# Attention over a sorted graph: head terms of the nodes kept in SBUF, and two gathered tiles in 32 groups brought by single-row transfers

**Trace summary.** The page is one execution under the profiler, slowest core; times in us unless marked ns, Lnnn a source line. Parts: engine busy times, 40 slices in busy tenths (PEclk is TensorE's granted clock), DMA queues, the critical chain, the costliest instruction groups (busy, mean ns, idle before and its releaser), DMA issues.

```text
span 7982.5 us, 202329 instructions
## 1 busy us (share of the span) xinstructions
PE 7030.2 (88%) x33441; PEld 5958.2 (75%) x33442; DVE 4970.5 (62%) x26902; ACT 1542.4 (19%) x6270; POOL 5828.9 (73%) x6174
## 2 busy tenths in 40 slices
PE   6888888888899999999989999999998999999998
PEld 5777777777677777777777777777777777777777
DVE  6877777777655555555555555555555555555555
ACT  3333333333411111111111111111111111111112
POOL 5777777777477777777757777777775777777776
PEclk6555555555555555555555555555555555555555
DMA  5444444444344444444434444444444444444443
GB/s 155 132 132 132 131 132 132 131 131 132 100 117 116 117 117 116 117 117 116 116 120 117 117 116 116 116 117 116 116 116 121 117 116 117 116 116 116 117 116 108
DMA packets 494033, 961.16 MB, mean 120 GB/s; under 512 B 210216, under 2 KB 274888, under 8 KB 492524
## 3 DMA queue, kind: packets, MB, share of 16 engines
q0 software_dynamic: 293376, 801.50, 35.2%
q1 hardware_dynamic: 164284, 136.58, 5.8%
q10 hardware_dynamic: 35156, 12.72, 0.7%
HBM read 919.55 MB, written 30.72 MB: 119 GB/s over the span
## 4 chain that ended last, share of the span: by engine, by line
POOL 31%; issue 24%; PE 15%; ACTq 13%; DMA 7%; DVE 6%; ACT 2%; DVEq 2%; POOLq 1%; SPq 0%
POOL G L803 30%; ACTq L1040 10%; PE ps L1826 4%; DMA G<-gat_rows,idx 2%; DMA G<-mp_rows,idx 2%; PE ps L1916 2%; PE ps L1788 2%; PE ps L1926 2%; ACTq L1039 2%; PE ps L1823 1%; ACTq L1037 1%; PE ps L1815 1%; DMA acc<-in_src 1%; ACT awin L1027 1%; POOL acc L803 1%
## 5 line engine op out<-in xcount | busy, mean ns | idle before, releaser
L803 POOL DMA_INDIRECT G<-mp_rows,idx x4116 | 3890.8, 945 | 1390.0 <-issue 1198.8
L1916 PE MATMUL ps<-awin,ring 32*128 32x128 f32 x9384 | 2407.4, 434 | 386.7 <-DVE ring L1592 357.8
L1916 PEld LDWEIGHTS ps<-awin,ring 32*128 32x128 f32 x9384 | 2083.2, 323 | 494.5 <-issue 272.2
L1926 PEld LDWEIGHTS ps<-selw,G 128*128 128x128 f32 x8232 | 1834.0, 328 | 393.4 <-issue 393.4
L1608 DVE TENSOR_TENSOR pen<-ps,G 128x512 f32<-128x512 f32 x1029 | 711.8, 692 | 2074.4 <-DMA G<-mp_rows,idx 1904.2
L1926 PE MATMUL ps<-selw,G 128*128 128x32 f32 x8232 | 1972.4, 404 | 0.0
L803 POOL DMA_INDIRECT G<-gat_rows,idx x1564 | 1488.7, 952 | 499.1 <-issue 440.7
L901 ACT COPY idx<-idx_all 128x4 int32 (+1 forms) x1568 | 299.7, 192 | 4638.0 <-issue 4638.0
L1619 DVE SCALAR_TENSOR_TENSOR junk<-pen,ps 128x128 f32<-128x128 f32 x4692 | 1047.7, 269 | 0.1
L1592 DVE TENSOR_TENSOR ring<-ring,ps 32x512 f32<-32x512 bf16 x1173 | 783.1, 668 | 0.0
L1826 PE MATMUL ps<-sel,weighted 128*128 128x32 f32 x3128 | 748.8, 404 | 0.0
(11 more groups left out here) (203 smaller groups left out, 6825.2 us busy)
## 6 DMA issues: line engine op xcount, KB each, us to landing
acc<-mp_rows SPq DMA_DIRECT2D x9216, 1.0 KB
acc<-mp_rows ACTq DMA_DIRECT2D x9216, 1.0 KB
G<-mp_rows,idx POOLq DMA_INDIRECT x4116
ring<-rel_dst SPq DMA_DIRECT2D x98, 512.0 KB
ring<-rel_dst SPq DMA_DIRECT2D x294, 128.0 KB
G<-gat_rows,idx POOLq DMA_INDIRECT x1564
mp_rows<-acc SPq DMA_DIRECT2D x36, 512.0 KB, 3.0
acc<-mp_rows,idx POOLq DMA_INDIRECT x432
```

Source lines behind the costliest of these rows:

```text
L803: pool.indirect_dma_start(out=to[:, t, :], out_offset=None, in_=table, in_offset=bass.IndirectOffsetOnAxis(ap=idx[:, T * u + t:T * u + t + ...
L1916: i = mm(PS[off % 2][:, D * t:D * t + D], selT[0:W, off % 4, P * t:P * t + P], awin[:, off % 4, :], start=True, stop=True)
L1926: i = mm(PS[2 + off % 2][:, 0:W], slot(k0, off)[:, t, 0:D], selw[:, off % 4, W * t:W * t + W], start=(t == 0), stop=(t == T - 1))
```

**Timings so far.**

- time, median of 3: 7978.22 us
- profiled execution: 7984.24 us, span 7982.5 us
- TensorE matmul busy: 7030.2 us (88%)
- TensorE weight load busy: 5958.2 us (75%)
- VectorE busy: 4970.5 us (62%)
- ScalarE busy: 1542.4 us (19%)
- GpSimd busy: 5828.9 us (73%)
- gathers in the attention stage: 1564, 1488.7 us busy
- gathers in the three layers: 4548, 4299.2 us busy
- mean granted TensorE clock: 0.511

**Task.**

```python
xh = (x @ W).reshape(-1, H, C)
alpha = (xh[dst] * a_i).sum(-1) + (xh[src] * a_j).sum(-1)
alpha = leaky_relu(alpha, 0.2)
amax = segment_max(alpha, dst)
ex = exp(alpha - amax[dst])
alpha = ex / (segment_sum(ex, dst) + 1e-16)
out = segment_sum(xh[src] * alpha[..., None], dst)
x = layernorm(x + out)
for l in range(3):            # h is emb, batch-normalised for l > 0
    hk = relu(concat([h[dst], h[src]]) @ linA_w[l].T + linA_b[l])
    w = sigmoid(hk @ linB_w[l].T + linB_b[l])
    prop = segment_sum(w * h[src], dst)
    emb = relu(concat([h, prop]) @ lin_w[l].T + lin_b[l])
x = layernorm(x + emb @ final_w.T + final_b)
```

**Patch.** The head terms `SI` of all node ranges that start at a multiple of eight are brought to SBUF once, 8 transfers by SyncE, are transposed by TensorE and copied by ScalarE into `siw` (columns of `xT`). A group's window starts at its smallest destination rounded down to a multiple of eight. Per group VectorE copies one column of `siw` at a register's address into `sm`, and adds the same column to the maximum; the transfer per group is gone. In groups 21 and (from the second body on) 5 of every 32, GpSimd gathers three tiles, and SyncE brings the fourth by 128 transfers of one row, into buffers of their own. The attention loops of all engines are 32 groups long. Several semaphores of VectorE's small steps are merged into one.

```diff
+AL = 8
+GAT_FAR = {21: 0}
+GAT_NEAR = {5: 1}
+    PH = W // AL
+    NW8 = -(-N // W)
+    BASEMASK = (1 << (N - 1).bit_length()) - AL
...
+        sirows = selT[:, :, GE // 2:GE].rearrange("p c (b r) -> p c b r", b=2)
+        siw = xT[:, 0:NW8 * W].rearrange("p (a c e) -> p c a e", c=PH, e=AL)[:, :, :, 0]
+        siP = [PS[6 + k][:, 0:2 * NW8].rearrange("p (c a) -> p c a", c=2) for k in range(2)]
+        gat_lone = [weighted[:, 2:4, :].rearrange("p a c -> p (a c)").rearrange("p (t c) -> p t c", t=T),
+                    ring[:, 4:8, TW:2 * TW]]
+        gat_ids = awin[0:1, :, :].rearrange("p a c -> p (a c)").bitcast(I32)
...
 # SyncE
+            for c in range(PH):
+                for b, (lo, hi) in enumerate(((0, P), (P, NW8))):
+                    sp.dma_start(sirows[0:hi - lo, c, b, :],
+                                 SI[AL * H * c + P * lo:AL * H * c + P * hi, :]
+                                 .rearrange("(a r) o -> a (r o)", r=P)).then_inc(si_in, 16)
...
-            def gat_window(k0, off, start):
-                if reached(k0, off, 4):
-                    sp.wait_ge(gat["rhs"], k0 + (off - 3))
-                sp.dma_start(sm[:, off % 4, 0, 0:1], SI[bass.ds(start * H, W * H), :]).then_inc(win_in[off % 4], 16)
+            def gat_eight_rows(n, part):
+                lo = ROWS * part
+                sp.load(sp_rows, gat_ids[:, P * n + lo:P * n + lo + ROWS])
+                for m, reg in enumerate(sp_rows):
+                    node = sp.snap(reg, min_val=0, max_val=N - 1)
+                    sp.dma_start(gat_lone[n][lo + m:lo + m + 1, T - 1, :], T0[bass.ds(node, 1), :]).then_inc(gat_rows_in[n], 16)
...
+            def gat_lone_rows(k0, off):
+                if off == 0:
+                    if reached(k0, off, 1):
+                        gat_eight_rows(GAT_NEAR[5], 15)
+                    if not (isinstance(k0, int) and k0 == LAST):
+                        gat_fetch_ids(GAT_FAR[21], k0, 21)
+                elif off <= 16:
+                    if off == 1:
+                        gat_slot_and_ids(k0, off, 21 - V, 16)
+                    gat_eight_rows(GAT_FAR[21], off - 1)
+                    if off == 16:
+                        gat_fetch_ids(GAT_NEAR[5], k0, 5 + V)
+                else:
+                    if off == 17:
+                        gat_slot_and_ids(k0, off, 5, 32)
+                    gat_eight_rows(GAT_NEAR[5], off - 17)
...
 # GpSimd
-            with pool.Fori(1, NG // U - 1) as turn:
-                k0 = turn * U
-                for off in range(U):
-                    gather(T0, Grows[:, off % U, :, :], T, off, k0, (gat["R"], k0 + (off - U + 1)))
+            def gat_gather(k0, off):
+                tiles = T if lane(0, k0, off) is None else T - 1
+                freed = (gat["R"], k0 + (off - U + 1)) if reached(k0, off, U) else None
+                gather(T0, slot(0, k0, off), tiles, off, k0, freed)
+            for off in range(V):
+                gat_gather(0, off)
+            with pool.Fori(1, BODIES) as turn:
+                for off in range(V):
+                    gat_gather(turn * V, off)
...
 # ScalarE
+            for k in range(2):
+                act.wait_ge(siw_ps, k + 1)
+                nc.scalar.copy(siw[:, 2 * k:2 * k + 2, :], siP[k]).then_inc(siw_kept, 1)
...
 # VectorE
+            then(v.tensor_single_scalar(baseI[0:QP, :], baseI[0:QP, :], BASEMASK, ALU.bitwise_and))
...
             def gat_mxs(k0, off, done=gat):
-                m, w = mx[:, off % 4, :], off % 4
-                dve.wait_ge(*done["window"](0, k0, off))
+                m, si = mx[:, off % 4, :], xT[:, bass.ds(base[off], 1)]
                 dve.wait_ge(done["mx"], k0 + (off + 1))
-                v.tensor_tensor(m[:, 1:2], m[:, 0:1], sm[:, w, 0, 0:1], ALU.add).then_inc(done["mxs"], 1)
+                v.tensor_copy(sm[:, off % 4, 0, 0:1], si).then_inc(done["mxs"], 1)
+                v.tensor_tensor(m[:, 1:2], m[:, 0:1], si, ALU.add).then_inc(done["mxs"], 1)
...
-            load_bases(0, 0, U)
-            for off in range(U):
-                gat_step(0, off)
-            with dve.Fori(1, NG // U - 1) as turn:
-                k0 = turn * U
-                load_bases(k0, -U, U)
-                for off in range(U):
-                    gat_step(k0, off)
+            def gat_eight(k0, lo):
+                load_bases(k0, lo - U if reached(k0, lo, 1) else 0, lo + U)
+                for off in range(lo, lo + U):
+                    gat_step(k0, off, V)
+            for lo in range(0, V, U):
+                gat_eight(0, lo)
+            with dve.Fori(1, BODIES) as turn:
+                for lo in range(0, V, U):
+                    gat_eight(turn * V, lo)
...
 # TensorE
+            pe.wait_ge(si_in, 16 * 2 * PH)
+            for c in range(PH):
+                for b, (lo, hi) in enumerate(((0, P), (P, NW8))):
+                    i = tr(siP[c // 2][:, c % 2, lo:hi], sirows[0:hi - lo, c, b, :], ident[0:hi - lo, 0:hi - lo])
+                if c % 2:
+                    i.then_inc(siw_ps, 1)
```

More of the change, by code:

```diff
@@ L49 @@
 PREP_CONST = PREP_ABLK + 13
-PREP_REL = PREP_CONST + 5
+PREP_REL = PREP_CONST + 7
 PREP_REL16 = PREP_REL + 1
@@ L144, in gnn_kernel @@
     PADDST = 16 * N
+    PH = W // AL
+    NW8 = -(-N // W)
+    BASEMASK = (1 << (N - 1).bit_length()) - AL
+    assert P == W * H and 2 * NW8 <= 512 and P < NW8 <= 2 * P and NW8 * W <= NP and (NW8 + 1) * P <= NA * H
     NONE16 = 255.0
@@ L326, in gnn_kernel @@
         si_out = sem("si_out")
+        si_in = sem("si_in")
+        siw_ps = sem("siw_ps")
+        siw_kept = sem("siw_kept")
         idx_ready = sem("idx_ready")
@@ L332, in gnn_kernel @@
         act_ids_in = sem("act_ids_in")
+        gat_rows_in = [sem(f"gat_rows_in{n}") for n in range(len(GAT_FAR) + len(GAT_NEAR))]
         sp_ids_in = sem("sp_ids_in")
-        win_in = [sem(f"win_in{n}") for n in range(4)]
         offs_in = [sem(f"offs_in{n}") for n in range(2)]
         gat_sems = {name: sem(f"gat_{name}") for name in (
-                    "selT sel pen sjT mx dg mxs ma hi r1 mid r2 e8s den den4 rhs e8 mnew dd mkept ex ex4 "
-                    "ee R nd tt acc").split()}
@@ L340, in gnn_kernel @@
-        gat_sems["al"] = [sem(f"gat_al{n}") for n in range(4)]
+                    "selT sel pen sjT mx dg mxs tops e8s den den4 rhs e8 mnew dd mkept ex ex4 "
+                    "ee R nd tt acc al").split()}
         mp_sems = {name: sem(f"mp_{name}") for name in (
                     "selT sel hwin win awin hk hidden part logit gate selw agg acc").split()}
-        def rows_landed(stage, k0, off):
-            whole = 64 * (NG // U - (off % U == U - 1))
-            return gathered[off % U], 8 * k0 + (stage * whole + 64 * (off // U + 1))
@@ L349, in window_landed @@
-        def window_landed(stage, k0, off):
-            whole = 16 * (NG // 4 - (off % 4 == 3))
-            return win_in[off % 4], 4 * k0 + (stage * whole + 16 * (off // 4 + 1))
         def offsets_landed(stage, k0, off):
             return offs_in[off // 4 % 2], 2 * k0 + (stage * 2 * NG + 16 * (off // U + 1))
[L358 to L362, removed]
@@ L364, in slot, with lanes, lane @@
-        def slot(k0, off):
-            return Grows[:, off % U, :, :] if lane(k0, off) is None else lone[:, lane(k0, off), :, :]
-        def gathers_landed(stage, k0, off):
-            if stage == 0 or off % U not in NEAR:
-                return rows_landed(stage, k0, off)
-            earlier = 8 * NG + (stage - 1) * (7 * BODIES * V + 64)
+        def lanes(stage):
+            return (FAR, NEAR) if stage > 0 else (GAT_FAR, GAT_NEAR)
+        def lane(stage, k0, off):
+            far, near = lanes(stage)
+            if off % V in far:
+                return far[off % V]
+            return near.get(off % V) if not (isinstance(k0, int) and k0 == 0) else None
@@ new lines, in slot @@
+        def slot(stage, k0, off):
+            n = lane(stage, k0, off)
+            if n is None:
+                return Grows[:, off % U, :, :]
+            return lone[:, n, :, :] if stage > 0 else gat_lone[n]
+        def gathers_landed(stage, k0, off):
+            u = off % U
+            whole, short = 64 * (NG // U - (u == U - 1)), 7 * BODIES * V + 64
+            earlier = sum(short if u in lanes(s)[1] else whole for s in range(stage))
+            if u not in lanes(stage)[1]:
+                return gathered[u], 8 * k0 + (earlier + 64 * (off // U + 1))
@@ L373, in gathers_landed @@
             so_far = (0, 48, 112, 160, 224)[off // U + 1] + 16
             if isinstance(k0, int):
-                return gathered[off % U], earlier + so_far + 7 * k0
-            return gathered[off % U], 7 * k0 + (earlier + so_far)
+                return gathered[u], earlier + so_far + 7 * k0
+            return gathered[u], 7 * k0 + (earlier + so_far)
         def single_rows_landed(stage, k0, off):
-            n, l = lane(k0, off), stage - 1
+            n, l = lane(stage, k0, off), stage - 1
@@ L381, in single_rows_landed @@
```

(147 more changed lines are left out.)

8 lines of the change are left out of this document (4 added, 4 removed).

**Effect.** The edit hardly moved the run time (-0.39%).

The changed kernel took 7949.81 us (median of 8 runs, 7945.54 to 7952.39); the kernel before, beside it, 7981.0 us (8 runs, 7975.97 to 7985.91). The ratio is 0.9961, 95% interval 0.995 to 0.9971: 31 us, 0.4%, faster.

The account below looks back on a forecast made before the run. The prediction took GpSimd's gathers, 1.25 us each, to bound the attention stage. From 7978 us it took 29 us for 23 gathers and added 1 us for a stall: 7950 us, range 7936 to 7966.

Parts of the forecast that it names:

- GpSimd sets the pace of the attention stage: Attention stage: gathers 1.25 us apart on GpSimd, four per group of 512 edges, 5.00 us a group; TensorE waits for rows.
- 23 gathers: Attention loop on GpSimd: 12 full bodies lose two gathers each, except one kept in the first, 2 x 12 - 1 = 23.
- The term: Attention stage, GpSimd: 23 gathers taken away at 1.25 us each save 29 us.
- a fall of 28 us: Whole kernel: 7978 - 29 + 1 = 7950 us, chance of faster 0.80.
- the extra copy: VectorE, attention groups: at most 0.194 us each, 15.5 us per 80 groups; 390 us in all, under GpSimd's 394 us.
- Longer loops: VectorE in the attention stage: loop turns four times rarer give back some of the 56.7 us lost at them.
- 5 us of delay: Kernel start: eight loads, eight transposes and two copies before VectorE's chain, which began at 78.0 us, cost some 5 us.
- the 1 us kept for a stall: Start, GpSimd: eight groups of buffers, 40 us, should prevent a stall; 1 us is kept for it.
- 256 rows per 32 groups: SyncE in the attention stage: gains 256 single rows per 32 groups, loses its window transfers; no time given.
- The strongest rival that the forecast named: Attention stage: VectorE becomes the bound, 5.05 us a group, 391 groups cost 20 us more, 7998 us; slower overall had 0.06.

**Why the prediction was right.**

- Main cause. The forecast was that GpSimd sets the pace of the attention stage with 1.25 us per gather, and that each gather taken away gives that back. It held: the 24 gathers that left GpSimd's queue are the cause of the 31 us. (The row that it was read from shows 319 gathers in 400 us and not 320, which leaves 1.25 us.) With all gathers put back on GpSimd, and the rest of the change kept, the kernel took 7977.08 us (ratio 0.9995 to the kernel before); with 24 gathers gone 7949.81 us (0.9961); with another 24 left out and brought by nobody 7919.72 us (0.9923). From first to last gather the stage went from 1963.8 to 1931.7 us at an unchanged pitch, 1.256 and 1.255 us.
- The count. The forecast took 23 gathers off. The trace has 1540 where there were 1564, so 24: the last seven groups, behind the loop, contain a group 5 as well, which was overlooked. The term was 29 us and should have been 30 us.
- The number. That 7950 us was forecast and 7949.81 us measured is in part luck. The forecast was a fall of 28 us from a median of 7978.22 us of three executions; measured were 31 us, from 7981.0 us of eight.
- VectorE. The forecast gave the extra copy up to 0.194 us per group and kept VectorE behind GpSimd. The copy lasts 0.148 us, and in a kernel that makes it three times per group each puts off what follows by about 0.06 us, since it overlaps its neighbours; that kernel took 7955.08 us, ratio 0.9963, no measurable loss. Longer loops did help VectorE, as foreseen: its idle time before the maximum fell from 56.7 to 23.4 us in 400, a saving that went only into TensorE's wait for rows, which rose from 27.2 to 46.3 us, and to 53.9 us with all gathers back on GpSimd, at an unchanged time.
- The start. Eight loads, eight transposes and two copies were put ahead of VectorE's chain, and 5 us of delay were forecast. VectorE's first selection came at 81.1 us and not 78.0, so 3.1 us later; counted from the first gather, which itself came 3.4 us earlier (68.5 and not 71.9 us), it came 6.5 us later. GpSimd went on at its pitch in both, in pauses of 0.3 us, and the 1 us kept for a stall was not needed.
- What was missed, though it did not show in the time. The forecast said of SyncE only that it gains 256 rows per 32 groups and loses its windows; it put no price on either, and so took for granted that the rows fit. They fit narrowly. SyncE's waits went from 336.9 us in 400 to 33.7 us: it now spends 4.52 us per group, where GpSimd needs 4.94 us. With the windows fetched by transfers as before and the single rows kept, SyncE spent 5.23 us per group and waited 2.3 us in 400, VectorE waited 73.9 us for the destinations that the same queue loads, and the kernel took 8070.34 us, ratio 1.0112. With the windows fetched and all gathers on GpSimd it took 7985.41 us, ratio 0.9992, so a window costs nothing where SyncE has time. So the head terms in SBUF, worth nothing alone (0.9995), are what makes room for the rows. That they made enough room was not worked out, and this part of the hit was luck. The strongest rival that the forecast named, VectorE as the new bound at 7998 us, was not the near danger; SyncE's issue time was.

The Trainium skill, "DMA: Bandwidth & Descriptors", section "SWDGE vs HWDGE vs iDMA", says that GpSimd computes the descriptors of its transfers in software, while SyncE and ScalarE have hardware for it. The traces here have 0.946 us of GpSimd for a gather of 128 rows and 0.228 us of SyncE for the transfer of one row; as the two move different amounts, no run here shows which of the two sets up the same transfer faster. Per row it is GpSimd that is cheaper: a tile of 128 rows costs it 1.25 us, and SyncE 16 times the 4.40 us that it spends on eight rows, some 70 us. The trade pays only because SyncE's time was unused. The same page, section "Issuing engines are not separate DMA queues", calls the time to initiate a transfer "usually small relative to the DMA itself". No run here shows the two side by side for a row of 1 KB, but the issuing was not negligible: 32 rows kept SyncE for 16.19 us, 0.51 us each, and in the kernel that took 8070 us SyncE's issuing set the pace.

**What to carry to other kernels.**

Where one queue sets the pace, price the change by what leaves that queue, count it exactly (remainders behind loops too), and multiply by the queue's pitch, gap included (1.25 us, not the 0.95 us busy). Then price the issue time of the engine that takes the work over, which the busy table does not show: its queue's waits are the room it has. Before the change they were 336.9 us in 400, or 4.21 us for each of 80 groups, and eight rows cost 4.40 us: the rows did not fit until the windows, 0.65 us, were taken off. After it 33.7 us were left. A part of a change that is worth nothing alone may be the part that makes that room, so try the parts alone and together before one is dropped.

**What the runs showed that was not expected.**

- A small VectorE instruction of one element per partition lasts about 0.145 us, but the next one starts about 0.06 us after it where, as here, its neighbours don't read what it writes: 160 more of them in 400 us, 23 us at full length, raised VectorE's busy time only from 327.6 to 333.2 us.
- Eight single-row transfers, with their register loads and all else that they bring with them, take 4.40 us of SyncE's time, a window transfer 0.65 us, and the changed kernel leaves SyncE 33.7 us in 400, 0.42 us per group or 13 us per 32 groups. The next tile moved to it would need some 70 us per 32 groups; by this estimate it does not fit there. That was not tried.
